# Attention scores of every graph from 32-row matmuls, in a new order of work

### What is the reference?

```python
for l in range(2):
    u = where(lower_or_upper, h @ (h @ W_left[l].T).T, h @ (h @ W_right[l].T).T) / sqrt(384)
    attention = exp(u) * adj / sum(exp(u) * adj)
    h = relu(layer_norm(attention @ (h @ W_lin[l].T + b_lin[l])))
x = layernorm(x + h)
q, k, v = heads(x @ Wq.T), heads(x @ Wk.T), heads(x @ Wv.T + bv)     # 12 heads of 32
a = softmax(q @ k.T * 384 ** -0.5 + adj)                             # per head
x = layernorm(x + (a @ v) @ Wo.T + bo)
```

### What was edited?

The timetable is replaced. In the new one no graph has a `stack` step, so `STACKED` is empty, every graph goes through `direct` and `direct_scores`, and the order of all other steps is a new one too. No function is changed. The first lines of the two timetables, and those with a step `stack` or `direct`:

```diff
@@ -34,71 +34,72 @@
 TIMETABLE = """
-0:load_w1 0:load_w2 0:w_hi1 0:load_xT 1:load_xT 0:load_w0 0:load_adj 0:w_hi2 0:w_lo1 0:x_hi 0:x_lo 1:load_adj 1:x_hi
-1:x_lo 0:w_lo2 0:m0_0 0:m0_1 1:masks 0:m_hi0_0 0:m_lo0_0 0:w_hi0 0:w_lo0 0:m0_2 3:load_xT 0:m_hi0_1 2:load_xT 0:load_w4
-0:m_hi0_2 0:m_lo0_1 0:m_lo0_2 0:load_rows 3:load_adj 2:x_hi 0:lin0 3:x_hi 1:u0 3:x_lo 1:mask0 0:u0 2:load_adj 1:side0
...
-6:m0_0 2:sum 2:bn_sum 3:gain 5:mask0 3:sum 3:bn_sum 6:m_hi0_0 0:stack 3:aggr_sum 6:m0_1 2:aggr_sum 3:var_sum 2:var_sum
-6:m_lo0_0 6:m_hi0_1 3:root_sum 4:lin0 4:lin_bias0 3:shift_sum 1:stack 6:m0_2 6:m_lo0_1 1:v_bias 2:root_sum 6:masks 3:x1
...
-5:relu 1:max0 0:v 2:qk_lo2 7:bn_ctx0 7:aggr_ctx0 0:v_bias 1:probs0 0:pT0 6:ctx0 5:h_hi 3:v 0:residual 2:stack 1:max1
...
-7:norm0 7:zT 6:norm0 0:p_copy1 2:s 1:live 1:prob_scale 4:m_hi1_0 7:relu 5:lin_bias1 2:scores0 2:max0 3:stack 4:m_lo1_0
...
-7:var_sum 7:root_sum 4:qk_lo1 7:shift_sum 4:qk_lo2 4:v_bias 5:direct 7:x1 7:xT 6:shift_sum 6:x1 5:direct_scores0 7:xT_hi
-7:xT_lo 6:xT 5:max0 5:residual 6:xT_hi 6:xT_lo 5:direct_scores1 6:qk0 5:probs0 4:stack 5:max1 5:probs1 6:qk1 6:qk_hi0
...
-6:direct 4:max2 4:probs1 4:min 6:direct_scores0 4:probs2 5:p_copy0 5:p_scale1 6:max0 4:nonzero 5:p_scale2 5:v_bias
...
-6:probs0 7:direct 6:min 6:nonzero 7:direct_scores0 7:max0 7:direct_scores1 6:probs1 5:o_hi 6:probs2 6:inverse 6:live
...
+0:load_w2 0:w_hi2 0:load_w1 0:w_hi1 0:load_xT 0:w_lo2 0:x_hi 0:x_lo 1:load_xT 1:x_hi 2:load_xT 0:w_lo1 1:load_adj 1:x_lo
+0:load_adj 0:masks 0:load_w0 0:m0_0 0:m_hi0_0 3:load_xT 0:w_hi0 3:x_hi 0:m_lo0_0 0:m0_1 0:m_hi0_1 3:x_lo 0:m0_2 0:w_lo0
+1:masks 0:m_hi0_2 0:m_lo0_1 1:lin0 2:x_hi 0:m_lo0_2 0:load_rows 1:u0 0:load_w5 0:u0 2:load_adj 0:lin0 0:load_w4 1:mask0
...
+0:qk_lo1 0:qk_hi2 3:xT 6:exp0 2:root_sum 3:xT_hi 7:u0 0:qk_lo2 4:relu 3:xT_lo 7:mask0 0:direct 2:shift_sum 5:zT 7:side0
+0:direct_scores0 2:x1 0:direct_scores1 7:lin0 2:xT 7:exp0 0:direct_scores2 0:max0 6:lin0 3:residual 5:relu 1:direct
...
+0:nonzero 6:scale0 4:m1_1 6:shift_ctx0 2:qk_lo2 6:norm0 7:shift_ctx0 1:min 4:m_hi1_0 0:live 7:norm0 4:m_hi1_1 2:direct
...
+0:prob_scale 0:p_scale0 3:direct 2:max0 4:m_lo1_2 3:direct_scores0 2:probs0 3:direct_scores1 5:u1 0:p_scale1 4:u1 2:max1
...
+4:qk_lo2 6:var_sum 7:xT 7:xT_hi 6:root_sum 5:v_bias 6:shift_sum 4:direct 7:xT_lo 4:direct_scores0 4:direct_scores1
+4:max0 2:store 6:x1 6:xT 4:direct_scores2 6:xT_hi 6:xT_lo 4:probs0 4:max1 4:v 4:probs1 5:direct 4:max2 6:qk0
...
+6:qk_lo2 5:min 4:p_scale1 6:direct 6:direct_scores0 5:nonzero 7:residual 4:p_copy0 6:max0 5:probs1 4:p_scale2 5:live
...
+4:p_copy1 4:p_copy2 7:direct 6:probs0 6:min 6:probs1 6:residual 7:direct_scores0 6:nonzero 6:live 7:max0 4:oT
...
 """
 SCHEDULE = [(int(entry[0]), entry[2:]) for entry in TIMETABLE.split()]
```

More of the change, by code:

```diff
@@ L36 @@
 TIMETABLE = """
-0:load_w1 0:load_w2 0:w_hi1 0:load_xT 1:load_xT 0:load_w0 0:load_adj 0:w_hi2 0:w_lo1 0:x_hi 0:x_lo 1:load_adj 1:x_hi
-1:x_lo 0:w_lo2 0:m0_0 0:m0_1 1:masks 0:m_hi0_0 0:m_lo0_0 0:w_hi0 0:w_lo0 0:m0_2 3:load_xT 0:m_hi0_1 2:load_xT 0:load_w4
-0:m_hi0_2 0:m_lo0_1 0:m_lo0_2 0:load_rows 3:load_adj 2:x_hi 0:lin0 3:x_hi 1:u0 3:x_lo 1:mask0 0:u0 2:load_adj 1:side0
-1:exp0 0:masks 0:mask0 0:side0 2:x_lo 1:lin0 0:scale_rows 0:lin_bias0 2:masks 0:load_w5 1:att0 0:exp0 0:att0 1:lin_bias0
-2:m0_0 3:masks 0:ctx0 0:bn_ctx0 1:ctx0 0:w_hi4 0:load_w3 0:aggr_ctx0 0:root_ctx0 1:bn_ctx0 0:w_hi5 1:aggr_ctx0
@@ L42 @@
[L42 to L56, removed]
@@ L57 @@
-4:m_lo0_2 6:load_adj 7:x_hi 4:masks 0:w_lo8 2:shift_ctx1 0:qk1 3:spread1 0:qk_lo0 3:scale1 2:norm1 3:shift_ctx1 4:u0
-2:gain 5:u0 4:mask0 0:qk_hi1 4:side0 3:norm1 7:x_lo 0:qk2 0:qk_lo1 0:w_hi9 1:v 0:w_lo9 0:qk_hi2 0:qk_lo2 4:exp0 6:x_lo
-6:m0_0 2:sum 2:bn_sum 3:gain 5:mask0 3:sum 3:bn_sum 6:m_hi0_0 0:stack 3:aggr_sum 6:m0_1 2:aggr_sum 3:var_sum 2:var_sum
-6:m_lo0_0 6:m_hi0_1 3:root_sum 4:lin0 4:lin_bias0 3:shift_sum 1:stack 6:m0_2 6:m_lo0_1 1:v_bias 2:root_sum 6:masks 3:x1
-0:s 0:scores0 2:shift_sum 6:m_hi0_2 2:x1 7:masks 6:m_lo0_2 5:side0 4:att0 0:scores1 3:xT 5:lin0 6:u0 2:xT 5:exp0 7:u0
@@ L62 @@
[L62 to L66, removed]
@@ L67 @@
-5:relu 1:max0 0:v 2:qk_lo2 7:bn_ctx0 7:aggr_ctx0 0:v_bias 1:probs0 0:pT0 6:ctx0 5:h_hi 3:v 0:residual 2:stack 1:max1
-7:root_ctx0 1:max2 6:bn_ctx0 0:pT1 1:probs1 6:aggr_ctx0 6:root_ctx0 7:spread0 5:h_lo 0:p_scale2 4:h_lo 3:v_bias 5:lin1
-6:spread0 7:scale0 7:shift_ctx0 4:m1_0 6:load_x 1:probs2 6:scale0 1:inverse 6:shift_ctx0 1:nonzero 0:p_copy0 1:min
-7:norm0 7:zT 6:norm0 0:p_copy1 2:s 1:live 1:prob_scale 4:m_hi1_0 7:relu 5:lin_bias1 2:scores0 2:max0 3:stack 4:m_lo1_0
-0:pT2 2:scores1 4:m1_1 4:m1_2 1:p_scale0 2:max1 1:pT0 2:scores2 2:probs0 0:p_copy2 4:m_hi1_1 4:m_hi1_2 4:m_lo1_1 6:zT
@@ L72 @@
[L72 to L86, removed]
@@ L87 @@
-2:root_out 4:qk_lo0 3:result 2:shift_out 7:bn_sum 2:result 4:qk_hi1 4:v 3:store 4:qk_hi2 7:aggr_sum 2:store 6:root_sum
-7:var_sum 7:root_sum 4:qk_lo1 7:shift_sum 4:qk_lo2 4:v_bias 5:direct 7:x1 7:xT 6:shift_sum 6:x1 5:direct_scores0 7:xT_hi
-7:xT_lo 6:xT 5:max0 5:residual 6:xT_hi 6:xT_lo 5:direct_scores1 6:qk0 5:probs0 4:stack 5:max1 5:probs1 6:qk1 6:qk_hi0
-5:direct_scores2 7:edge_bias 5:max2 6:residual 4:s 6:qk2 5:min 5:probs2 5:nonzero 6:qk_hi1 6:qk_lo0 4:scores0 5:live
-4:max0 4:probs0 5:inverse 6:qk_lo1 4:scores1 5:prob_scale 6:qk_hi2 5:v 4:max1 5:p_scale0 4:scores2 6:qk_lo2 5:pT0
@@ L92 @@
-6:direct 4:max2 4:probs1 4:min 6:direct_scores0 4:probs2 5:p_copy0 5:p_scale1 6:max0 4:nonzero 5:p_scale2 5:v_bias
-4:inverse 4:live 6:direct_scores1 5:pT1 5:p_copy1 4:prob_scale 5:pT2 6:max1 6:direct_scores2 6:max2 5:p_copy2 5:oT
-6:probs0 7:direct 6:min 6:nonzero 7:direct_scores0 7:max0 7:direct_scores1 6:probs1 5:o_hi 6:probs2 6:inverse 6:live
-4:p_scale0 7:probs0 4:p_scale1 5:o_lo 6:prob_scale 7:max1 6:v 7:direct_scores2 7:probs1 7:max2 4:p_scale2 7:min 7:probs2
-7:v 4:pT0 6:v_bias 6:p_scale0 5:y 7:nonzero 6:pT0 6:p_scale1 6:pT1 6:p_scale2 7:inverse 6:p_copy0 6:pT2 6:p_copy1 4:pT1
@@ L97 @@
-7:live 7:prob_scale 6:p_copy2 4:residual 4:p_copy0 4:pT2 7:p_scale0 7:p_scale1 7:v_bias 5:add 6:oT 4:p_copy1 4:p_copy2
-6:o_hi 7:pT0 7:p_scale2 7:pT1 5:bn_out 4:oT 5:aggr_out 5:var_out 5:root_out 7:pT2 7:p_copy0 6:o_lo 4:o_hi 5:shift_out
-6:y 7:p_copy1 4:o_lo 6:add 7:p_copy2 7:residual 6:bn_out 7:oT 7:o_hi 6:aggr_out 6:var_out 4:y 7:o_lo 5:result 4:add
-6:root_out 5:store 6:shift_out 4:bn_out 7:y 4:aggr_out 4:var_out 7:add 4:root_out 7:bn_out 6:result 7:aggr_out
-4:shift_out 4:result 7:var_out 6:store 7:root_out 7:shift_out 7:result 4:store 7:store
+0:load_w2 0:w_hi2 0:load_w1 0:w_hi1 0:load_xT 0:w_lo2 0:x_hi 0:x_lo 1:load_xT 1:x_hi 2:load_xT 0:w_lo1 1:load_adj 1:x_lo
@@ new lines @@
+0:load_adj 0:masks 0:load_w0 0:m0_0 0:m_hi0_0 3:load_xT 0:w_hi0 3:x_hi 0:m_lo0_0 0:m0_1 0:m_hi0_1 3:x_lo 0:m0_2 0:w_lo0
+1:masks 0:m_hi0_2 0:m_lo0_1 1:lin0 2:x_hi 0:m_lo0_2 0:load_rows 1:u0 0:load_w5 0:u0 2:load_adj 0:lin0 0:load_w4 1:mask0
+1:side0 1:load_x 0:scale_rows 0:w_hi5 0:mask0 0:load_w3 1:exp0 2:x_lo 1:lin_bias0 1:edge_bias 2:m0_0 0:lin_bias0 0:side0
+2:masks 0:exp0 0:w_hi4 1:att0 1:ctx0 2:m_hi0_0 0:att0 0:ctx0 1:bn_ctx0 1:aggr_ctx0 0:bn_ctx0 0:aggr_ctx0 2:m0_1 2:m0_2
+0:root_ctx0 0:spread0 0:scale0 0:shift_ctx0 2:m_hi0_1 1:root_ctx0 3:load_adj 0:w_lo4 0:norm0 1:spread0 3:edge_bias
@@ new lines @@
+1:scale0 2:m_lo0_0 0:zT 3:lin0 2:m_hi0_2 1:shift_ctx0 3:masks 2:m_lo0_1 2:m_lo0_2 1:norm0 0:relu 0:w_lo5 0:edge_bias
+1:zT 3:u0 2:u0 2:lin0 0:h_hi 0:h_lo 1:relu 1:h_hi 2:mask0 1:h_lo 3:mask0 0:m1_0 3:side0 3:exp0 2:side0 2:exp0
+2:lin_bias0 3:att0 2:att0 0:m_hi1_0 0:w_hi3 3:lin_bias0 2:ctx0 2:bn_ctx0 3:ctx0 2:aggr_ctx0 2:root_ctx0 0:m1_1 3:bn_ctx0
+2:spread0 2:scale0 0:w_lo3 0:m1_2 0:load_w8 2:shift_ctx0 0:m_hi1_1 3:aggr_ctx0 3:root_ctx0 0:m_lo1_0 3:spread0 0:m_lo1_1
+3:scale0 2:norm0 3:shift_ctx0 2:zT 1:lin1 0:load_x 1:lin_bias1 3:norm0 3:zT 2:relu 2:h_hi 0:m_hi1_2 0:lin1 2:load_x
@@ new lines @@
+2:h_lo 0:m_lo1_2 1:u1 3:load_x 0:lin_bias1 3:relu 1:mask1 4:load_xT 3:h_hi 1:side1 1:exp1 0:load_w6 0:w_hi6 2:lin1
+1:att1 3:h_lo 6:load_xT 0:u1 0:w_lo6 1:ctx1 2:m1_0 0:mask1 5:load_xT 0:w_hi8 1:bn_ctx1 1:aggr_ctx1 2:m1_1 0:side1
+5:load_adj 5:x_hi 2:m1_2 0:load_w7 4:x_hi 1:root_ctx1 2:m_hi1_0 0:exp1 1:spread1 1:scale1 0:w_lo8 0:att1 4:x_lo
+2:lin_bias1 2:m_lo1_0 0:w_hi7 0:ctx1 1:shift_ctx1 2:m_hi1_1 0:bn_ctx1 7:load_xT 2:m_hi1_2 2:m_lo1_1 5:x_lo 1:norm1
+0:aggr_ctx1 4:m0_0 2:m_lo1_2 0:root_ctx1 2:u1 4:m_hi0_0 0:load_w9 2:mask1 0:spread1 0:scale1 4:m_lo0_0 3:u1 0:shift_ctx1
@@ new lines @@
+5:masks 1:gain 0:norm1 2:side1 4:m0_1 4:load_adj 4:m0_2 4:masks 2:exp1 2:att1 3:mask1 1:sum 0:gain 1:bn_sum 3:lin1
+3:side1 4:m_hi0_1 1:aggr_sum 4:m_lo0_1 4:m_hi0_2 0:sum 2:ctx1 6:x_hi 4:m_lo0_2 3:exp1 7:x_hi 1:var_sum 6:x_lo 0:bn_sum
+3:att1 3:lin_bias1 1:root_sum 0:aggr_sum 1:shift_sum 4:u0 2:bn_ctx1 5:u0 1:x1 3:ctx1 0:var_sum 7:x_lo 2:aggr_ctx1
+2:edge_bias 3:bn_ctx1 7:load_adj 0:w_hi9 0:w_lo9 5:mask0 4:mask0 3:aggr_ctx1 2:root_ctx1 6:m0_0 3:root_ctx1 4:lin0
```

(46 more changed lines are left out.)

### Where does the old version spend its time?

The page is one execution under the profiler, slowest core; times in us unless marked ns, Lnnn a source line. Parts: engine busy times, 40 slices in busy tenths (PEclk is TensorE's granted clock), DMA queues, the critical chain, the costliest instruction groups (busy, mean ns, idle before and its releaser), DMA issues.

```text
span 222.7 us, 5028 instructions; the slowest of 8 cores (216.5 to 222.7 us)
## 1 busy us (share of the span) xinstructions
PE 189.5 (85%) x1648; PEld 145.2 (65%) x1648; DVE 167.4 (75%) x621; ACT 127.3 (57%) x367; POOL 83.8 (38%) x116
## 2 busy tenths in 40 slices
PE   5369999999999999587996849999999676769990
PEld 5348778786887878465955747777668365545850
DVE  0404679688969887496997749899999795899672
ACT  3304547356736542356779483943764694898752
POOL 2040730000492296003254600189547400456801
PEclk9967999999999999999999988999999997967998
DMA  7899600682503202222013440000000320000012
GB/s 194 235 280 173 234 7 3 138 269 85 126 3 62 91 4 63 74 62 54 0 25 77 106 113 6 0 4 35 35 3 0 98 61 24 3 3 0 1 38 106
DMA packets 14361, 16.12 MB, mean 72 GB/s; under 512 B 1920, under 2 KB 12928, under 8 KB 14208
## 3 DMA queue, kind: packets, MB, share of 16 engines
q1 hardware_dynamic: 14336, 15.80, 26.1%
HBM read 11.28 MB, written 1.57 MB: 58 GB/s over the span
## 4 chain that ended last, share of the span: by engine, by line
PE 39%; DVE 19%; SPq 17%; issue 7%; DMA 7%; POOL 6%; ACT 2%; POOLq 0%; DVEq 0%; ACTq 0%
PE psum L424 29%; SPq L386 17%; DMA input_or_hT<-xT_dram 4%; PE psum L486 3%; DMA stacked_or_probs<-qkT 3%; PE psum L558 2%; DVE scores_or_probsT L878 2%; DVE qkT L744 2%; POOL z L1006 2%; POOL z L1009 2%; PE psum L572 2%; POOL actT_lo L985 1%; PE psum L530 1%; DVE bn L791 1%; DVE z L853 1%
## 5 line engine op out<-in xcount | busy, mean ns | idle before, releaser
L424 PE MATMUL psum<-actT_hi,w_hi 128*128 128x256 f16 x144 | 40.7, 282 | 5.6 <-POOL actT_lo L985 5.6
L682 ACT ACTIVATE stacked_or_probs<-scores_or_probsT,minus_max 128x128 f32<-128x128 f32 x96 | 37.1, 391 | 8.5 <-DVE minus_max L887 8.5
L424 PE MATMUL psum<-actT_lo,w_hi 128*128 128x256 f16 x144 | 40.6, 282 | 0.0
L424 PE MATMUL psum<-actT_hi,w_lo 128*128 128x256 f16 x144 | 40.6, 282 | 0.0
L1023 POOL TENSOR_TENSOR stacked_or_probs<-stacked_or_probs,prob_scale 128x512 f32<-128x512 f32 x24 | 24.5, 1043 | 42.6 <-DVE prob_scale L924 42.5
L878 DVE CUSTOM_DVE_ANT_0 scores_or_probsT<-psum,edge_bias 128x128 f32<-128x128 f32 x96 | 21.9, 284 | 11.6 <-PE psum L530 10.7
L611 ACT ACTIVATE sidesT_hi<-psum 128x512 f16<-128x512 f32 x24 | 14.2, 595 | 25.5 <-PE psum L424 25.2
L991 POOL TENSOR_TENSOR root<-moments,half_power 128x1 f32<-128x1 f32 x16 | 9.0, 567 | 50.6 <-DVE moments L799 50.4
L744 DVE TENSOR_TENSOR sidesT_lo<-psum,sidesT_hi 128x512 f16<-128x512 f32 x24 | 16.2, 681 | 11.5 <-ACT sidesT_hi L611 11.4
L424 PE MATMUL psum<-x1T_hi,w_hi 128*128 128x256 f16 x72 | 20.4, 283 | 1.7 <-DVE x1T_lo L744 1.7
L424 PEld LDWEIGHTS psum<-actT_hi,w_hi 128*128 128x128 f16 x144 | 14.6, 101 | 9.1 <-issue 6.0
(11 more groups left out here) (103 smaller groups left out, 520.1 us busy)
## 6 DMA issues: line engine op xcount, KB each, us to landing
stacked_or_probs<-weights_dram SPq DMA_DIRECT2D x7, 576.0 KB, 7.6
stacked_or_probs<-qkT SPq DMA_DIRECT2D x60, 48.0 KB, 2.0
scores_or_probsT<-weights_dram SPq DMA_DIRECT2D x3, 576.0 KB, 6.6
input_or_hT<-xT_dram SPq DMA_DIRECT2D x8, 192.0 KB, 4.3
x_nat<-x_dram SPq DMA_DIRECT2D x8, 192.0 KB, 3.6
out_dram<-x SPq DMA_DIRECT2D x8, 192.0 KB, 1.9
row<-rows_dram SPq DMA_DIRECT2D x1, 1152.0 KB, 10.8
adj_nat<-adj_dram SPq DMA_DIRECT2D x8, 64.0 KB, 4.0
```

The source lines that it names most:

```text
L424: last = pe.matmul(to, lhs(lh, t), rhs(rh, t), start=(t == 0 and k == 0), stop=(t == HC - 1 and k == 2))
L682: last = act.activation(probs[s][:, h, :], scores_or_probsT[s][:, h, :], ACT.Exp, bias=minus_max[s][:, h:h + 1], accum_out=row_sum[s][:, h ...
```

### How fast was the old version?

| what | value |
|---|---|
| time, median of 3 (lowest to highest) | 224.68 us (224.44 to 225.0) |
| the profiled execution's own time, and its span on the slowest core | 224.65 us, 222.7 us |
| spans of the eight cores | 216.5 to 222.7 us |
| busy PE (TensorE) | 189.5 us (85%) |
| busy DVE (VectorE) | 167.4 us (75%) |
| busy ACT (ScalarE) | 127.3 us (57%) |
| busy POOL (GpSimd) | 83.8 us (38%) |
| chain that ended last | PE 39%; DVE 19%; SPq 17%; issue 7%; DMA 7%; POOL 6%; ACT 2% |

### What did the forecast say?

TensorE, busy for 85% of the span, was taken as the bound. Gains of 12.4 + 0.6 + 2.5 = 15.5 us at most, less some 7.5 us of bank waits, left 8 us: 216.7 us, range 210.0 to 224.0 us.

### Faster or slower?

Faster: a run takes 2.9% less time than it did.

| what | before | after |
|---|---|---|
| time, median (lowest to highest) | 224.56 us (224.14 to 225.0) | 217.95 us (217.21 to 218.36) |
| ratio to before, 95% interval | | 0.9708 (0.9669 to 0.9747) |
| span of the slowest core; of all cores | 222.7; 216.5 to 222.7 us | 215.2; 211.0 to 215.2 us |
| busy PE, DVE, ACT, POOL on the slowest core | 189.5, 167.4, 127.3, 83.8 us | 189.3, 166.9, 127.2, 86.6 us |
| TensorE idle (span less busy) | 33.2 us | 25.9 us |

The runs of before in this table stood beside the kernel after on the same chip.

What follows compares the result with a forecast made beforehand.

Steps and rivals of the forecast that it cites:

- 12.4 us of waits for copies go: TensorE before the five stacked graphs: idle until copies landed, 12.4 us in all, up to 3.0 us each; all removed.
- The score matmuls cost 0.6 us less: Score products on TensorE: five stacked graphs take 4.8 us, five more direct ones would take 4.2 us, 0.6 us less.
- The clock gives back 2.5 us: Two windows with clock at 0.83 where PE idled: 15.2 us of matmul at full clock gives back about 2.5 us.
- Waits for four banks take 7.5 us back: Direct products need four of eight banks; one of three waited 1.5 us for VectorE; five more take some 7.5 us.
- The head doesn't move: Head of the kernel: it loads the same weights and inputs first, so its time should not move.
- The way to the slower side: Five new direct products each wait 3.4 us for score reductions: 17 us replaces 12.4 us, 229 us; slower had chance 0.17.

### Why was the prediction nearly right?

The main cause is shown. TensorE stood idle until SBUF copies of the attention operands had landed, 7.4 to 12.4 us a core; scoring from 32-row matmuls needs no copies, so the waits go. With the direct products alone, in the old order, the kernel took 214.81 us against 222.32 us, 0.9681 of its time, where the whole change left 0.9708. With the whole change and all 60 copies issued again, nothing waiting for them or behind them, it took 0.967.

- **The time.** 216.7 us was forecast and 217.95 us measured, inside 210 to 224 us; 8 us were expected and 6.6 us came. That it came so near is partly luck: on the slowest cores 2.5 us from the clock did not come, and 5.2 us in place of 7.5 us came back in other waits, which nearly makes up for it.
- **12.4 us of waits for copies go: right.** The kernel after has no such wait. But 12.4 us was read from the slowest core only; on the other seven it was 7.4 to 10.7 us, so the term was a little large for the kernel as a whole.
- **The score matmuls cost 0.6 us less: right in sign, 1.1 us measured.** All direct products take 6.2 us for 288 instructions of 32 rows, against 7.3 us for the mix. The row groups run at once: there is one direct matmul every 0.022 us (36 in 0.78 us a graph, 0.23 us each), and one stacked matmul, which fills three of the four row groups, every 0.080 us (60 in 4.8 us, 0.24 us each). The Trainium skill (TensorE: Matmul & The Clock Gate, Part 3: Packing small matmuls) says that 32-row slices in different row groups run concurrently; the trace agrees by these numbers.
- **The clock gives back 2.5 us: wrong.** This is a term that failed. TensorE's busy time stayed at 189.3 us against 189.5 us, though the score matmuls alone took 1.1 us less; on cores 0 to 3 it rose by 1.1 us, and the median of their clocks fell from 0.967 to 0.953. One of the two windows that were counted on, 130 to 140 us, rose from 0.83 to 1.00, but 170 to 180 us fell from 1.00 to 0.83 and 180 to 200 us stayed at 0.82 to 0.84.
- **Waits for four banks take 7.5 us back: over-sized.** It was 1.5 us for one wait, times five. Idle time before direct products rose by 4.3 us (2.9 to 7.2 us); only 2.1 us of that is waiting for score reductions to free banks, and 1.5 us is waiting for the low halves that the product itself reads. With the direct products alone, in the old order, the waits for score reductions stayed at 1.5 us before direct products, and 1.7 us came up before other products: one wait out of three graphs was no price per graph.
- **What the sum left out.** The new order was counted as free, and brought a new wait of 2.3 us for the first norm, while 3.4 us of waits for values and for low halves went. On the slowest cores TensorE's listed waits fell from 27.4 to 20.2 us: 12.4 us went and 5.2 us came. These 7.2 us, and not 12.4, are close to the 7.5 us by which the span is shorter.
- **The head doesn't move: right.** The wait for the low halves of the first inputs is 5.6 us before and after on the slowest cores.
- **The way to the slower side** (each direct product stands for a whole graph's reductions, 3.4 us, 229 us in all) did not happen: on the slowest core there are two such waits, the longer of 2.5 us.

Where the rest of the possible gain stays is only partly settled. VectorE is busy for 54.6 of 60 us from 90 to 150 us after, where it was 47.8 us on the slowest core before. With the minimum over the scores taken over 8 of its 128 columns, 12 us less in that step, the kernel takes 213.36 us, 3.1 us less than the kernel with 60 unread copies on the same chip, whose ratio is that of the kernel after. So VectorE is part of the new limit and not all of it.

### What carries over to other kernels?

Price a transfer by the waits that end on it, not by its share of the chain: here 38 us of issues were 12.4 us of idle TensorE, and 6.6 us of time came from taking them away. When a step is replaced together with its order, run the replacement in the old order first: here it did all of the work. A page of the Trainium skill (DMA: Bandwidth & Descriptors, Rules for kernel authors) advises to issue a DMA early and wait for it late; the runs agree, since the same copies cost 12.4 us of waits in the old order, which puts other work behind their issue, and 30.8 us in the new one, where the kernel took 1.1253 of the time of before.

### What did the runs show that was not expected?

- A queue of issues is a resource of its own. Copies of 48 KB left SyncE one every 0.63 us and landed in 2.0 us; 60 of them that nobody waited for cost nothing that could be measured, but 12 ahead of one store held its buffer's next writer for 11.0 us, and the kernel took 1.0208 of the time of before in place of 0.967 with the store ahead.
- The granted clock fell to 0.50, the lower of its two levels (1.2 GHz), in 100 to 110 us of the run with stacked copies in the new order, while TensorE stood for copies until 105.5 us, 9.1 us in all. The matmuls of that run took 194.9 us in place of 189.5 us before.
